# Scores computed twice, with queries and with keys on partitions, in the first of two attentions

### What does this kernel compute?

```python
x = x + attn_a(layernorm(x), ...)     # its own layernorm, 16 heads of 16, rotary, causal; adds its input
x = x + ffn(layernorm(x), ...)        # blockwise FP4 quantisation, silu(gate) * up, down
x = x + attn_b(layernorm(x), ...)     # 16 heads of 16, a bias by position, no mask
x = x + ffn(layernorm(x), ...)

# attn_a, from q, k, v on:
q, k = apply_rope(q), apply_rope(k)
scores = jnp.einsum('bhid,bhjd->bhij', q, k) / jnp.sqrt(jnp.float32(D_HEAD))
scores = scores * mask + (1.0 - mask) * -1000000000.0
probs = jax.nn.softmax(scores, axis=-1)
out = jnp.einsum('bhij,bhjd->bhid', probs, v)
```

### What does the change do?

The first attention gets a new function; the second keeps the old one under the name `attention_flat`. In the new one a tick handles two heads and one query tile. q and k are cut into two float32r parts (high, and the rest), and three products of parts lie on 48 partitions; a second head lies at partition 64. `score` gives scores with queries on partitions, used for the row maximum alone. The maxima are turned (`turn_max`), negated, cut into two parts and written as two more rows into `q_stack`, against rows of ones in `k_stack`. `score_turned` multiplies the other way round, so that scores less the maximum arrive with keys on partitions, and `exps` reads them from PSUM. The mask is added by a bf16 matmul of the identity with a triangle. The parts go through HBM as four-byte numbers. Values are weighed with up to 512 queries at once.

```diff
+def attention(nc, name, rotary, x_src, x_dst, scratch, ident, w, vecs, tables, ffn_weights=None):
...
+        parts = sb("parts", [P, 2, 2, L], F32R)
+        q_stack = [sb(f"q_stack{t}", [P, HT // 2, L], F32R) for t in range(DT)]
+        k_stack = [sb(f"k_stack{t}", [P, HT // 2, L], F32R) for t in range(DT)]
...
+        s_ps = [ps(f"s_ps{i}", [P, 2, L]) for i in range(2)]
+        st_ps = ps("st_ps", [P, 2, L])
...
+            def load_max(p, t, g):
+                sp.wait_ge(m_low, at(p, 4, 2 * t + g + 1))
+                for f in range(2):
+                    for part in range(2):
+                        row = 64 * f + SROWS + part
+                        sp.dma_start(q_stack[t][row:row + 1, 2 * g:2 * g + 2, :].bitcast(FP32),
+                                     m_parts[HT * f:HT * (f + 1), part, :].bitcast(FP32))\
+                            .then_inc(m_loaded[t][g], 16)
...
+            def score_max(b, s):
...
+                if rotary:
+                    dve.tensor_reduce(out=top[:, g, :].rearrange("p (f c) -> p f c", f=2)[:, :, col],
+                                      in_=s_ps[s % 2][:, :, 0:keys_of(qt)], op=ALU.max, axis=AX.X)\
+                        .then_inc(max_done, 1)
...
+            def exps(b, s, f):
...
+                act.activation(probs[:, ko % 2, 2 * pr + f, first:L], st_ps[:, f, first:L], ACT.Exp,
+                               scale=SCALE if rotary else 1.0).then_inc(exp_done, 1)
...
+            def score(b, s):
...
+                since(pe, max_done, n - 1)
+                for f in range(2):
+                    rows = slice(64 * f, 64 * f + SROWS)
+                    ins = pe.matmul(s_ps[s % 2][:, f, 0:keys], q_stack[t][rows, hp, qt * P:(qt + 1) * P],
+                                    k_stack[t][rows, hp, 0:keys], start=True, stop=True, skip_group_check=True)
+                if rotary:
+                    for f in range(2):
+                        ins = pe.matmul(s_ps[s % 2][:, f, keys - P:keys], ident16[:, :], mask_qk[:, :],
+                                        start=False, stop=True, skip_group_check=True)
+                ins.then_inc(s_done, 1)
+
+            def score_turned(b, s, f):
...
+                rows = slice(64 * f, 64 * f + SROWS + 2)
+                if r % 8 == 0 and f == 0:
+                    pe.wait_ge(m_loaded[t][g], at(b, 64, 64))
+                since(pe, exp_done, n - 1)
+                ins = pe.matmul(st_ps[:, f, first:L], k_stack[t][rows, hp, kt * P:(kt + 1) * P],
+                                q_stack[t][rows, hp, first:L], start=True, stop=True, skip_group_check=True)
+                if rotary:
+                    ins = pe.matmul(st_ps[:, f, first:first + P], ident16[:, :], mask_kq[:, :],
+                                    start=False, stop=True, skip_group_check=True)
...
+                ins.then_inc(st_done, 1)
+
+            def weigh(p, t, g, ko):
...
+                pe.wait_ge(exp_done, at(p, 2 * TICKS, 32 * t + 16 * g + 4 * ko + 4))
+                for j in range(G):
+                    ins = pe.matmul(o_ps[VW * j:VW * (j + 1), first:L], values[:, kt, HT * t + G * g + j, :],
+                                    probs[:, ko % 2, j, first:L], start=(ko == 0), stop=True,
+                                    tile_position=(0, VW * j), skip_group_check=True)
+                ins.then_inc(pv_done, 1)
...
+            def body(b):
+                for s in range(TICKS):
...
+                    if ok(b):
+                        score_turned(b, s, 0)
+                    if ok(score_unit(b, s)[0]):
+                        score(b, s)
+                    if ok(b):
+                        score_turned(b, s, 1)
+                    unit = weigh_unit(b, s)
+                    if unit and ok(unit[0]):
+                        weigh(*unit)
...
-def attention(nc, name, rotary, x_src, x_dst, scratch, ident, w, vecs, tables, ffn_weights=None):
+def attention_flat(nc, name, rotary, x_src, x_dst, scratch, ident, w, vecs, tables, ffn_weights=None):
...
-        attention(nc, "b", False, x2, x3, scratch, ident,
...
+        attention_flat(nc, "b", False, x2, x3, flat, ident,
```

More of the change, by code:

```diff
@@ L79 @@
 UNTIE = 1.0 - 2.0 ** -23
+F32R = mybir.dt.float32r
+TICKS = 32
+FAR = -1e30
+PREP_TICK = 5
+CONST_TICK = 28
+SROWS = 3 * DH
+HANK = 3 * VW + 3 * P + L
+NI = 4
+Q_SLOTS = (0, 0, 1)
+K_SLOTS = (0, 1, 0)
+KT_ORDER = (0, 3, 1, 2)
+QT_ORDER = (0, 1, 3, 2)
+PV_LAG = 3
+STATS_TICK = {True: (3, 10), False: (4,)}
+APPLY_TICK = {True: (9, 16), False: (15,)}
+ROPE_LAG = 4
+HIGH_LAG = {True: 7, False: 1}
+JOBS = ((1, "turn_max", (0, 1), 0),
+        (3, "turn_o", (1, 1), -1),
+        (5, "turn_heads", 0, -1),
+        (6, "turn_heads", 1, -1),
+        (8, "out", 0, -1),
+        (9, "turn_max", (1, 0), 0),
+        (10, "out", 1, -1),
+        (11, "turn_o", (0, 0), 0),
+        (12, "item", 2, 1),
+        (15, "item", 3, 1),
+        (17, "turn_max", (1, 1), 0),
+        (18, "value", 0, 1),
+        (19, "turn_o", (0, 1), 0),
+        (20, "value", 1, 1),
+        (22, "turn_z", 0, 2),
+        (24, "turn_z", 1, 2),
+        (25, "turn_max", (0, 0), 1),
+        (26, "item", 0, 2),
+        (27, "turn_o", (1, 0), 0),
+        (29, "item", 1, 2))
 def at(index, per, n):
@@ L1370, in build @@
     x1, x2, x3 = (nc.dram_tensor(f"x_after_{n}", (B, L, D), FP32, kind="Internal").ap() for n in ("a", "ffn", "b"))
-    scratch = [nc.dram_tensor(f"qk_parts{i}", (NPART, P, L), BF16, kind="Internal").ap() for i in range(4)]
+    scratch = [nc.dram_tensor(f"qk_rows{i}", (HT // 2, 2, 3, DH, L), FP32, kind="Internal").ap() for i in range(4)]
+    flat = [nc.dram_tensor(f"qk_parts{i}", (NPART, P, L), BF16, kind="Internal").ap() for i in range(4)]
     with ExitStack() as ctx:
@@ L1381, in build @@
         feed_forward(nc, "f1", x1, x2, ident, wgu_t, wd_t)
-        attention(nc, "b", False, x2, x3, scratch, ident,
-                  {k: io["b_w" + k] for k in ("q", "k", "v", "o")},
-                  {k: io["b_" + k] for k in ("bq", "bk")},
-                  {"bv": io["b_bv"], "bo": io["b_bo"], "bias": io["b_bias"]})
+        attention_flat(nc, "b", False, x2, x3, flat, ident,
+                       {k: io["b_w" + k] for k in ("q", "k", "v", "o")},
+                       {k: io["b_" + k] for k in ("bq", "bk")},
+                       {"bv": io["b_bv"], "bo": io["b_bo"], "bias": io["b_bias"]})
         feed_forward(nc, "f2", x3, io["out"], ident, wgu_t, wd_t)
```

611 lines of the change are left out of this document (added).

### What does the profiler show before the change?

The page is one execution under the profiler, slowest core; times in us unless marked ns, Lnnn a source line. Parts: engine busy times, 40 slices in busy tenths (PEclk is TensorE's granted clock), DMA queues, the critical chain, the costliest instruction groups (busy, mean ns, idle before and its releaser), DMA issues. The chain is left out here.

```text
span 4167.2 us, 98560 instructions
## 1 busy us (share of the span) xinstructions
PE 3675.3 (88%) x29218; PEld 2442.3 (59%) x29218; DVE 3466.4 (83%) x9674; ACT 2109.2 (51%) x4487; POOL 1038.6 (25%) x889
## 2 busy tenths in 40 slices
PE   4888888889887889888599999999999997988898
PEld 2555555555554666666366666666666665666666
DVE  7888888888886899998488888888887886999997
ACT  3555666656564223232366666666666664232222
POOL 3333333333331222322211111111111110222222
PEclk9999999999998999999799999999999998999999
DMA  4454354354342111111533333333333320111111
GB/s 97 84 104 80 74 101 89 76 106 82 74 95 46 30 43 40 38 38 38 144 66 71 72 70 58 58 62 57 71 72 69 69 52 21 38 38 41 40 40 35
DMA packets 268210, 268.62 MB, mean 64 GB/s; under 512 B 23760, under 2 KB 257104, under 8 KB 267856
## 3 DMA queue, kind: packets, MB, share of 16 engines
q1 hardware_dynamic: 257616, 247.62, 28.4%
q10 hardware_dynamic: 10240, 16.79, 1.6%
HBM read 163.65 MB, written 83.89 MB: 59 GB/s over the span
## 5 line engine op out<-in xcount | busy, mean ns | idle before, releaser
L597 DVE CUSTOM_DVE_ANT_0 b_biased<-b_s_ps,b_table 128x512 f32<-128x512 f32 x1024 | 693.2, 685 | 196.4 <-PE b_s_ps L851 185.7
L745 ACT ACTIVATE b_probs<-b_t_ps 128x512 f32<-128x512 f32 x1024 | 609.5, 595 | 429.5 <-PE b_t_ps L861 429.4
L861 PE MATMUL b_t_ps<-b_flip,b_shifted 128*128 128x128 f32 x4096 | 635.6, 278 | 0.7 <-DVE b_shifted L608 0.4
L861 PEld LDWEIGHTS b_t_ps<-b_flip,b_shifted 128*128 128x128 f32 x4096 | 527.8, 144 | 118.0 <-DVE b_shifted L608 13.9
L597 DVE CUSTOM_DVE_ANT_0 a_biased<-a_s_ps,a_table 128x128 f32<-128x128 f32 (+3 forms) x1024 | 487.6, 486 | 110.4 <-PE a_s_ps L851 38.1
L745 ACT ACTIVATE a_probs<-a_t_ps 128x128 f32<-128x128 f32 (+3 forms) x1024 | 441.0, 435 | 251.8 <-PE a_t_ps L861 230.9
L861 PE MATMUL a_t_ps<-ident,a_shifted 128*128 128x128 f32 x2560 | 472.0, 283 | 106.3 <-DVE a_shifted L608 100.8
L851 PE MATMUL b_s_ps<-b_k_stack,b_q_stack 96*128 96x512 bf16 x1024 | 404.5, 396 | 78.3 <-issue 53.3
L608 DVE TENSOR_SCALAR b_shifted<-b_biased,b_top 128x512 f32<-128x512 f32 x768 | 434.2, 565 | 0.0
L861 PEld LDWEIGHTS a_t_ps<-ident,a_shifted 128*128 128x128 f32 x2560 | 298.1, 143 | 230.7 <-DVE a_shifted L608 123.3
L1348 PE MATMUL f_down<-wd_t,f_h_t 128*128 128x256 f32 x1536 | 405.2, 420 | 6.9 <-DVE f_x_out L1222 5.2
(11 more groups left out here) (161 smaller groups left out, 6032.8 us busy)
## 6 DMA issues: line engine op xcount, KB each, us to landing
qk_parts<-a_parts SPq DMA_DIRECT2D x64, 384.0 KB, 2.6
a_q_stack<-qk_parts SPq DMA_DIRECT2D x192, 128.0 KB, 4.5
a_k_stack<-qk_parts SPq DMA_DIRECT2D x192, 128.0 KB, 4.4
qk_parts<-b_parts SPq DMA_DIRECT2D x64, 384.0 KB, 2.5
b_q_stack<-qk_parts SPq DMA_DIRECT2D x192, 128.0 KB, 4.4
b_k_stack<-qk_parts SPq DMA_DIRECT2D x192, 128.0 KB, 4.6
a_swapped<-a_plain ACTq DMA_DIRECT2D x128, 128.0 KB, 2.1
a_x_in<-in_x SPq DMA_DIRECT2D x16, 512.0 KB, 5.0
```

The lines of the kernel that those rows point to most:

```text
L597: dve.tensor_tensor_reduce(out=biased[:, n % RING, 0:keys], in0=s_ps[n % RING][:, 0:keys], in1=table[:, 0 if rotary else head, first:first ...
L745: act.activation(probs[:, u % 2, m % G, 0:keys // P, :], t_ps[m % 2][:, 0:keys].rearrange("p (k q) -> p k q", q=P), ACT.Exp, scale=-1.0 if ...
L861: ins = pe.transpose(t_ps[m % 2][:, k * P:(k + 1) * P], shifted[:, m % RING, k * P:(k + 1) * P], (ident if rotary else flip)[:, :])
```

### How fast was the old version?

| | |
|---|---|
| median of 3 runs | 4169.54 us (4162.54 to 4170.56) |
| the profiled execution | 4169.01 us, span 4167.2 us |
| TensorE matmul (PE) busy | 3675.3 us, 88% |
| VectorE (DVE) busy | 3466.4 us, 83% |
| ScalarE (ACT) busy | 2109.2 us, 51% |
| GpSimd (POOL) busy | 1038.6 us, 25% |
| HBM traffic | 163.65 MB read, 83.89 MB written |

### What happened to the run time?

Slower: a run takes 16.5% more time than it did.

The changed kernel takes 4857.93 us, the median of 4 runs (4821.73 to 4882.79), against 4170.05 us before (4162.54 to 4172.20): 1.1647 times as long, with a 95% interval of 1.1571 to 1.1722. The profiled execution took 4821.73 us. The forecast was 3,910 us.

A forecast was written before the change was run, and what follows sets the result against it. TensorE alone was to bound the first attention at 62 to 63 us a batch against 78.9; 16 batches save about 265 us, a longer pipeline fill returns some 10, giving 3,910 us, 8 times in 10 between 3,760 and 4,070.

The forecast's parts named there:

- VectorE would stop setting the pace: First attention: VectorE's work falls from 68 to about 43 us a batch, so it no longer limits the pace.
- the shifts: VectorE work in the first attention that the change removes, 25.8 us a batch.
- the maxima: VectorE's pass over the scores becomes 32 plain maxima over two heads, 27.5 us against 30.5 us a batch before.
- TensorE alone would then set the end: First attention: with VectorE at about 43 us, TensorE's 56 to 67 us a batch alone decides the time.
- the larger transfers would not matter: Transfers grow with four-byte parts but are issued a stage ahead; engines' share was 0.43, so little was put on them.
- the price of TensorE's work: First attention, a batch: about 40 us left, plus 9 to 20 for second scores and 7 for masks: 56 to 67.
- the turns: TensorE loses the 160 turns of a batch in the first attention, 29.4 us, leaving about 40 us.
- The forecast's way to the other side: Strongest way to slower (0.15): float32r at quarter bf16 rate, 26 us more per score set, batch about 115, kernel about 4,750.
- half the bf16 rate: Milder float32r case for the first attention's score products: nearly the whole gain is eaten.
- the 62 to 63 us of the forecast: Time expected for a batch of the first attention, against 78.9 us before; 16 batches save about 265 us.

### Why was the prediction wrong?

The forecast was 3,910 us with 0.82 for faster; the kernel took 4,858 us, 16% more than before. The main cause is TensorE's clock in the first attention. It was granted at 0.98 of full speed from 500 to 1,300 us before and at 0.70 after, with 483 of these 800 us at half, 1.2 GHz. The same six steps (two turned products of 256 columns with a mask each, between them a pair of score products of 384 columns with its masks) take 1.54 us at the full clock and 2.41 us at half. The fall of the clock goes back to the form of the new score products, small ones that read 48 or 50 of the 128 partitions and stand between masks that read all: with as many products, masks and columns, but the score products reading all 128 partitions (each then sums two heads), the kernel took 4,274 us and the clock was 0.88. That wins back 584 of the 688 us lost, through the clock and through closer steps at the full clock (1.15 us for the six) together.

- That VectorE would stop setting the pace was right. Its busy time fell from 68 to 41 us a batch, where 43 were named (the forecast's own terms, 68 less 25.8 for the shifts and 3.0 for the maxima, give 39); its maxima cost 26.4 us a batch where 27.5 us were named.
- That TensorE alone would then set the end was right as well, but for some waits for ScalarE, and so was it that the larger transfers would not matter: no wait for a transfer stands among TensorE's waits, and the engines' share fell from 0.44 to 0.29.
- **The step that failed is the price of TensorE's work, 56 to 67 us a batch.** It took products as columns at the rate of the old ones, and took for granted, without a word, that the clock would stay where it was. A batch took 118.5 us.
- A smaller part of this holds at the full clock. The stretches there give about 84 to 88 us a batch, 20 to 25 us over the forecast. The six steps stream for some 0.61 us, but took 1.54 us. The load of the weights stands open in front of each narrow product, 183 ns for float32r at the full clock: a product of 256 columns stood 0.32 us ahead of its mask, and 0.22 us when the same operands were read as bf16, with a load of 93 ns; the six steps then took 1.25 us. And what followed a mask stood 0.16 us behind it with narrow products of either type, but 0.04 us where the score products read all 128 rows. Also, 29.4 us was taken off for the turns, though busy times of groups on TensorE overlap and add up to more than the engine's own.
- The Trainium skill, TensorEngine Tiling (Array Packing), Key Properties, says that changing the tiling mode drains TensorE. The trace agrees, as far as 0.16 against 0.04 us can show it.
- The larger part is the clock. From 84 to 118.5 us a batch is 16 x 34.5 = 550 us; if the 483 us at half had shrunk as the six steps do, a batch would have taken 93 us, and the clock's part would be 410 us. Both are estimates, of the 660 us by which the first attention grew. In the changed kernel the clock fell 16 of 37 times though TensorE was recorded as busy without a break in the six microseconds ahead. Score products on 72 rows, spaced as those on 128, gave a clock of 0.80 and 4,416 us, against 0.88 and 4,274 us: the number of rows read counts by itself. Read as bf16 on the same 48 or 50 rows, they gave 0.81 and 4,481 us: the loads, and the gaps that come with them, count as well. One more product of 128 rows ahead of each turned score raised the clock to 0.84 and left the time at 4,836 us.
- The Trainium skill, TensorE: Matmul & The Clock Gate, Part 1, says that the half-speed state is the default and that activity releases it. The trace agrees in that added work raised the clock from 0.70 to 0.84; and it shows that the clock can fall to half while TensorE is recorded as busy (734 of 800 us, 92%).
- The forecast's way to the other side, float32r streaming at a quarter of the bf16 rate, named 4,750 us and so nearly the right time for a wrong reason. In the trace a float32r product streams no slower than bf16: at the full clock the turned product stands 0.32 us ahead of its mask with 256 columns and 0.37 us with 384, or 0.05 us for 128 columns more. (At half the bf16 rate, which the forecast said would eat nearly the whole gain, its own terms give 80 us a batch, so all of it.)
- The waits for ScalarE are a lesser cause. With the sine product one tick earlier the longest wait fell from 3.2 to 1.2 us, and the kernel took 4,719 us, 139 us less, with the clock still at 0.74.

What stays open is how the loss divides between gaps, weight loads and rows: a run that changed the loads changed the gaps with them, and only the step from 72 to 128 rows moved one of the three alone. All of these runs were taken once. With 128 rows, 104 us are still lost: there 498 turned products began in 610 us at the full clock, 78 us a batch against 78.9 before, and the clock was at half for the other 190 us, falling only in waits of 3.1 and 3.5 us. So the waits seem to be what is left; a kernel without them was not tried, and no run here reaches the 62 to 63 us of the forecast.

### What carries over to other kernels?

Where a change moves work to TensorE, ask of each product how many rows carry data, how long its weight load is, and whether its neighbours use the array in the same way; columns alone price it too low. Watch the granted clock of the stretch beside the busy share, since an engine busy nine tenths can be running at half speed, and then every term of a sum taken at the full clock is wrong at once. Whether it pays to group small products that use the array in different ways, rather than to alternate them, was not tried here.

### What did the runs show of the hardware?

- The clock halved while TensorE was recorded as busy in each of the six microseconds ahead of it, in 16 of 37 falls of the changed kernel and in 14 of 43 with the sine product earlier. In each run that left the masks out, read bf16, added a product or read 72 or 128 rows, every fall had a wait ahead of it. In the changed kernel the clock came back, for example, at 1040.0 us, while two float32 products of 512 columns on 128 rows, begun at 1036.7 us, ran at half.
- Added work was free where the clock rose with it: with 64 more products of 512 columns a batch the kernel took 4,836 us, within the 4,822 to 4,883 us of the runs without them, and the clock went from 0.70 to 0.84.
- A load of float32r weights of 128 columns took 183 ns at the full clock, one of bf16 weights 93 ns; the rate of streaming was the same (0.45 and 0.44 ns a column, from 128 to 512 columns of a turned product ahead of its mask).
- The kernel before kept 0.98 with 160 turns in each batch; turns did not hold the clock down there.
